# The expert numbers of a top-2 mixture of experts, read by TensorE eight at a time

## The edit

TensorE has two sets of eight registers. At every eighth tile one load instruction fills a set with the expert numbers of the next eight tiles (seven in the last group), and a value with its bounds is taken from each register; the other tiles load nothing.

```diff
-            expert = {}
+            expert, GROUP = {}, 8
+            held = [[pe.alloc_register(f"{name}_e{s}_{i}") for i in range(GROUP)] for s in range(2)]
+
+            def read_experts(g):
+                first, last = g * GROUP, min((g + 1) * GROUP, TILES)
+                regs = held[g % 2][0:last - first]
+                pe.load(regs, expert_at[0:1, first:last])
+                for i, reg in enumerate(regs):
+                    expert[first + i] = pe.snap(reg, min_val=0, max_val=E - 1)
...
             def expert_gate_up(n):
-                e = expert[n] = pe.value_load(expert_at[0:1, n:n + 1], min_val=0, max_val=E - 1)
+                if n % GROUP == 0:
+                    read_experts(n // GROUP)
+                e = expert[n]
```

## What the kernel has to compute

```python
router_probs = jax.nn.softmax(jnp.einsum('bsh,he->bse', x, router), axis=-1)
topk_probs, topk_idx = jax.lax.top_k(router_probs, TOP_K)          # TOP_K = 2
...
gate = jnp.einsum('th,ehd->etd', x_flat, experts_gate)             # h 256, d 128
up = jnp.einsum('th,ehd->etd', x_flat, experts_up)
expert_out = jnp.einsum('etd,edh->eth', jax.nn.silu(gate) * up, experts_down)
routed = jnp.einsum('eth,te->th', expert_out, coef)
return routed.reshape(b, s, h) + shared_out
```

## Where the time went without the edit

| | us |
|---|---|
| time, median of 3 runs | 2259.92 (2257.19 to 2262.16) |
| the profiled execution's own time | 2258.25 |
| its span | 2256.5 |
| PE busy (matmuls) | 1785.9 (79%) |
| PEld busy (weight loads) | 1476.5 (65%) |
| DVE busy | 1662.7 (74%) |
| ACT busy | 1137.7 (50%) |
| POOL busy | 974.2 (43%) |

### One profiled run, no edit

The page is one execution under the profiler, slowest core; times in us unless marked ns, Lnnn a source line. Parts: engine busy times, 40 slices in busy tenths (PEclk is TensorE's granted clock), DMA queues, the critical chain, the costliest instruction groups (busy, mean ns, idle before and its releaser), DMA issues. The chain is left out here.

```text
span 2256.5 us, 41638 instructions
## 1 busy us (share of the span) xinstructions
PE 1785.9 (79%) x12330; PEld 1476.5 (65%) x12330; DVE 1662.7 (74%) x3870; ACT 1137.7 (50%) x2912; POOL 974.2 (43%) x1161
## 2 busy tenths in 40 slices
PE   3999476766988879788587888278888688888999
PEld 1777465654666679688355555178887566657998
DVE  1555799985999868544588888467777599977776
ACT  1333477773666644355355555233333366665555
POOL 0000132322665547300477775467776366642221
PEclk8999689996999989999699999689999899998999
DMA  5000980002000012344200000000000100000000
GB/s 177 1 0 0 335 313 0 0 0 70 1 0 0 0 57 76 104 150 141 74 28 28 27 27 15 19 1 0 0 0 1 38 1 0 0 0 11 19 23 24
DMA packets 90076, 99.42 MB, mean 44 GB/s; under 512 B 6177, under 2 KB 85109, under 8 KB 89973
## 3 DMA queue, kind: packets, MB, share of 16 engines
q1 hardware_dynamic: 83829, 81.38, 10.9%
q0 software_dynamic: 6144, 16.79, 2.3%
HBM read 39.95 MB, written 58.20 MB: 43 GB/s over the span
## 5 line engine op out<-in xcount | busy, mean ns | idle before, releaser
L1379 POOL TENSOR_TENSOR L_prob<-L_raw,L_inv 128x512 f32<-128x512 f32 x192 | 206.2, 1074 | 233.2 <-DVE L_inv L1177 232.6
L1293 ACT ACTIVATE L_pt<-ps 128x512 f32<-128x512 f32 x192 | 114.7, 597 | 150.4 <-PE ps L1014 146.1
L1160 DVE TENSOR_REDUCE L_neg_max<-ps 128x8 f32<-128x616 f32 x192 | 152.4, 794 | 46.7 <-PE ps L998 46.2
L84 PE MATMUL ps<-L3f_xt_hi,L3f_w_hi 128*128 128x256 f32 x512 | 149.4, 292 | 5.5 <-DVE L3f_w_lo L1436 5.5
L2208 ACT ACTIVATE L3f_act<-ps,expert_b 128x256 f32<-128x256 f32 x256 | 107.3, 470 | 91.3 <-PE ps L84 91.3
L1270 ACT ACTIVATE L_raw<-ps,L_neg_max 128x77 f32<-128x77 f32 x384 | 118.6, 337 | 55.6 <-DVE L_neg_max L1160 55.3
L84 PE MATMUL ps<-L3f_xt_lo,L3f_w_hi 128*128 128x256 f32 x512 | 145.5, 284 | 0.0
L84 PE MATMUL ps<-L3f_xt_hi,L3f_w_lo 128*128 128x256 f32 x512 | 145.4, 284 | 0.0
L1390 POOL DMA_INDIRECT w_ffn<-slots,slot_at x64 | 64.3, 1004 | 163.1 <-POOLq L135 152.3
L1014 PE MATMUL ps<-ident,L_prob 128*128 128x128 f32 x768 | 129.0, 292 | 2.5 <-ACT L_pt L1296 2.5
L768 POOL TENSOR_TENSOR L0f_hq<-L0f_h_magic,L0f_magic 128x1024 bf16<-128x1024 f32 x32 | 60.6, 1893 | 143.6 <-ACT L0f_h_magic L715 143.6
(11 more groups left out here) (395 smaller groups left out, 6411.5 us busy)
## 6 DMA issues: line engine op xcount, KB each, us to landing
slots<-zero_rows SPq DMA_DIRECT2D x6, 5760.0 KB, 35.8
w_ffn<-slots SPq DMA_DIRECT2D x39, 256.0 KB, 2.7
slots<-w_ffn SPq DMA_DIRECT2D x39, 256.0 KB, 2.2
x_resid<-in_x SPq DMA_DIRECT2D x1, 4096.0 KB, 17.1
out_x<-x_resid SPq DMA_DIRECT2D x16, 256.0 KB, 2.1
w_ffn<-in_w_t SPq DMA_DIRECT2D x2, 1024.0 KB, 8.9
w_ffn<-in_expert_w SPq DMA_DIRECT2D x2, 1024.0 KB, 6.4
ctx_t<-in_ctx_t SPq DMA_DIRECT2D x1, 1232.0 KB, 5.5
```

The costliest lines, as they stand in the source:

```text
L84: last = pe.matmul(out, lhs[a], rhs[b], start=start and i == 0, stop=stop and i == 2)
L1160: v.tensor_reduce(nm, sc, X_AXIS, ALU.max, negate=True).then_inc(maxed, 1)
L1293: a.activation(pt[:, m, :, t * P:(t + 1) * P], c.ps[:, PT_BANK + n % 2, :].rearrange("p (i s) -> p i s", i=NP), ACT.Copy).then_inc(pt_done, 1)
L1379: g_.tensor_tensor(prob[:, n, 0:HC * C64].rearrange("p (h s) -> p h s", s=C64), src[:, :, 0:C64], by.broadcast_to([P, HC, C64]), ALU.mult)
```

## Measured

New time over old: 0.991, so faster.

The changed kernel took 2236.3 us (median of 5 runs, 2235.85 to 2245.16) against 2259.92 us before (median of 5 runs, 2252.3 to 2262.16): 23.6 us less by the medians. The ratio is 0.991, 95% interval 0.9889 to 0.9932, which is 15 to 25 us. The profiled execution took 2238.58 us (span 2236.9, before 2256.5).

A forecast was written before the change was run, and what follows sets the result against it. TensorE was taken to set the pace in the 39 expert tiles. 34 tiles losing 0.41 us each gain 14 us, five longer group reads lose 7 to 9: net 6 us gained, 2254.0 us, range 2247.0 to 2260.5.

The forecast's parts named there:

- Where the time would come from: Expert tiles, 3.49 us each at TensorE's pace: the read's gap before gate/up goes in 34 of 39, later work shifts rigidly.
- The size of the gap: Between the transposes of the hidden rows and the first gate/up matmul: 0.41 us idle a tile, 14 us gained over 34.
- Eight register operations and checks behind a load: In TensorE's queue at five group reads: seven further pairs each, 1.4 to 1.75 us a group, 7 to 9 us lost.
- The way to the other side: Expert tiles: a costly register step stays in each, 5 us gained; each group stalls over 2 us; then 2262 us.
- My first theory of a read: Before gate/up, each step adds its full queue slot to idle time: load 0.4 us, operation and check together about 0.4.

## Afterwards

### Why the prediction was wrong

**The main cause of the outcome.** The gain is the reading of expert numbers (a load of a register, a register operation and a range check) that TensorE's queue no longer does for each tile right behind its wait for the product of Silu and up. There the queue has no lead over the array: in the kernel before, the product ended at 1003.48 us, and the load of the number started at 1003.5, when the last matmul ahead of it was starting too. So the array stands still for most of the read: the weight loads of gate/up waited 25.5 us for 39 reads, and 4.5 us for five. Between the first and the last Silu of the expert tiles it took 132.4 us before and 112.0 after, and the rest of the span stayed (2124.1 and 2124.9 us). That it is the place is shown by the kernel before with all 39 loads and checks kept but moved behind the previous tile's gate/up matmuls: its tiles took 107.6 us and the kernel 2231.4 us (one run). With the reads moved only from behind the transposes of the hidden rows to just ahead of that one wait, the tiles took 110.1 us. Fewer loads and dropped checks each gave a part because the place was left as it was: without the checks but with 39 loads the tiles took 125.2 us, with loads of eight and 39 checks 123.2, with loads of eight and no check 112.0.

**Where the time would come from: right.** I forecast that TensorE sets the pace in the tiles, that the gap before gate/up is the read, that it would close in 34 tiles, that everything behind it would shift rigidly, and that the end would follow. All of this held: from one Silu to the next it took 3.46 to 3.57 us before and 2.81 to 2.97 after where no read lies between, and the rest of the span was the same within 0.8 us.

**The size of the gap: 0.41 us, wrong.** The prediction had 34 tiles lose 0.41 us each, 14 us. I took it from the idle time of the matmuls. It is counted from the printed end of the transposes, but without a read gate/up starts 0.14 us behind their start although they are printed with 0.38. From start to start it was 0.80 us and became 0.14: 0.66 us a tile, not 0.41, and 34 x 0.25 = 8.5 us more than I had. This is the larger part of the miss. The Trainium skill, in "Perfetto Trace Analysis", section "Tensor Engine Instruction (MATMUL, LD_WEIGHTS)", says that the profiler estimates the end of a TensorE instruction and doesn't observe it. The overlap of 0.24 us in this trace agrees with that, but no run here tells an estimated end from work that really overlaps. The row of the weight loads, 0.65 us a tile with a single cause, would have given the right term; the matmuls' row split the same waits in two and put 6.5 us down to VectorE.

**Eight register operations and checks behind a load: wrong too.** I let each group pay seven further pairs of operation and check, 7 to 9 us in all. In the trace a group has one operation of 0.15 us and no check. A read of eight costs 1.00 us from start to start where one of one cost 0.80, and the last one, of seven, costs more (its load took 1.08 us against 0.60). The five waited 4.5 us where five single ones would have waited 3.3: 1.2 us, not 7 to 9. The diff showed that another call takes the values from the registers, and I assumed that it brings the same instructions.

The forecast was 14 gained less 8 lost, 6 us, 2254.0; the kernel took 2236.3. With both terms set right the sum is 34 x 0.66 - 1.2 = 21.2 us, against 20.4 in the tiles, 21.0 in the waits of the weight loads, and 23.6 by the medians. The remaining 2 to 3 us of the medians are within the interval of the ratio, which spans 15 to 25 us; its middle, 0.991, is 20.3 us.

**The way to the other side,** a costly step that stays in each tile while each group stalls over 2 us, so that the kernel gets slower (2262 us), didn't come. With loads of eight and the checks put back in each tile such a step does stay (0.28 us a tile), and even then the kernel was faster than before, at 2249.97 us against 2258.7.

**My first theory of a read was wrong in one size too.** I priced its parts by the distance of their starts in the queue, 0.4 us for the load and 0.4 for operation and check. Taken out alone the load gave 0.37 us a tile and the operation with its check 0.18. Of the distances part is hidden: the transposes start 0.1 us behind the load and keep the array busy meanwhile, and the idle times say what is left.

### What to carry to other kernels

Before counting how often a queue does a slow step, ask where it stands: the same load and check cost 0.65 us a tile behind a wait, and nothing behind twelve matmuls that were ready. Read a register one iteration ahead, behind a run of work that waits for nothing and ahead of the queue's next wait. For a gap on TensorE use the idle time of the weight loads or the distance from start to start; and look up, in the instructions and not in the source, what a read of a register consists of.

### What the runs showed of the hardware

The queue of TensorE ran 1.0 us ahead of the array behind twelve matmuls: a load that stands behind them started 0.4 us after the first and 1.0 us before the last, with nine of the twelve still to start. Behind six matmuls it was 1.1 us. The Trainium skill, in "TensorE: Matmul & The Clock Gate", section "Architectural detail: the array is 16× 32×32, not 1× 128×128", gives TensorE a queue of 64 entries. A lead of nine matmuls and their weight loads fits in it, and no run here shows where it ends.

The time of a load doesn't go by the number of registers alone. By the medians one number took 0.30 us, two 0.54 and eight 0.60, and the last group of the changed kernel, of seven, took 1.08:

```profile
L1629 PEldq TENSOR_LOAD <-L1f_expert_at x1: 1077/1077/1077, 1032.4 to 1032.4; - x1
```

What sets these steps was not tried. Nor was why a load of one takes 0.58 us behind the down matmuls and 0.30 elsewhere.

Outside the expert tiles, where the kernels have the same work, the profiled executions took from 2121.9 us (loads of eight with checks, mean granted clock 0.926) to 2129.3 us (39 reads just ahead of the wait for the product, 0.921); what makes this difference was not tried. Differences of under 5 us between these kernels can be seen in their tiles and not in a single time.
